# First pair's queries as 16-bit products with GpSimd's last splits rearranged, and the experts' biases as three 16-bit products

## The chip, the cores and the metric

The kernel runs on the 8 cores of one Trainium2 chip, each core on 4 of the 32 sequences, without any exchange between cores. The time is that of the slowest core, in microseconds of the device; runs of the kernel before gave 131.71, 131.80 and 131.95 us, the median is 131.8.

## The reference

Four residual blocks on `x` (32 sequences of 128 rows and 128 columns), each on the layer-normalised rows. The last two are those that the change touches.

```python
x = x + xattn0(layernorm(x), ctx)     # one head, the 32 largest scores kept of 128
x = x + ffn0(layernorm(x))            # 64 small networks of 16 hinges
xn = layernorm(layernorm(x)) * gamma + beta      # second attention, 16 heads of 64
q = xn @ w_q;  k, v = split(ctx @ w_kv)
x = x + (softmax(q * 64**-0.5 @ k.T) @ v @ w_out + b_out) * tanh(gate)
xn = layernorm(x)                     # experts, all 8 computed, 2 of 8 with a weight
g = top-2 of softmax(xn @ Wg + bg), normalised
h = gelu(xn @ W1[e] + b1[e]);  eo = h @ W2[e] + b2[e]
x = x + sum_e g[e] * eo[e]
```

The outputs are 32-bit. Where the kernel uses 16-bit products it writes each factor as a sum of an upper and a lower 16-bit number and adds three products: upper by upper, upper by lower, lower by upper.

## The kernel before, in words

A core holds its 4 sequences as 4 blocks of 128 rows and treats them as two pairs (256 columns). The order on each engine is written out by hand in the function of that engine; semaphores join them. There is no planner.

SyncE issues all transfers in a fixed order: inputs and first weights, then, once the first pair's scores are masked (`a_p`), the experts' weights, with the query weights `wq` behind the third expert.

GpSimd makes the split weights (`split_kv` for the second attention's keys and values, `split_steps` for the experts: scale, scale, lower part of W1, lower part of W2), the inverse standard deviations (`invert`), three bias additions to `x`, and in the second attention the normalisation of the probabilities (L393), 16 of them (two for each of 8 units; a unit is one sequence and 8 heads). Steps of the experts' splits are put between these normalisations by `go_on`.

ScalarE makes the upper parts of the experts' weights (`upper_w1`, `upper_w2`), copies results out of PSUM, and computes exponentials and gelus. VectorE makes maxima, reciprocals, copies, the hinges of the first feed-forward block, and the statistics of the layer norms.

Before the second attention, keys and values are made by 16 `fill` steps. Then TensorE makes the first pair's queries, 8 chunks of 128 columns, one 32-bit product each (L553), from `x32`, which ScalarE copies (L877). The second pair's queries come in four steps of two chunks (`queries_1`, L563) between the first units' scores (L584), transposes (L595) and products with the values (L609).

The experts run in 16 steps s = 8p + e (pair p, expert e). In step s TensorE does the first layer of step s + 2 (L632 to L634, 12 products), then the second layer of step s (L676 to L678, 24 products). ScalarE makes the gelus and the upper half of the hidden layer (L975), VectorE its lower half (`split_h`, L1259) and adds the weighted result (`combine`, L1275). In steps 1 and 9 TensorE transposes the gates of a pair, ScalarE copies them (`copy_gates`, L952), and in steps 2 and 10, between the first layer and the second, two 32-bit products with `b2e` give the gates' sum of the biases b2 (`expert_biases`, L707). VectorE adds it in steps 3 and 10 (L1281). VectorE's work in a step is written so:

```python
split_h(s + 2); combine(s); add_expert_biases(...)   # the last in s = 3 and s = 10
```

Of the kernel before, what the change touches and what calls it, by code (L numbers as in the profile page):

```python
# [26 lines left out]
P = 128  # L27
# [19 lines left out]
W2SCALE = 256  # L47
SCALE_A = P ** -0.5
# [31 lines left out]
def build(nc, t, out):  # L80
    with ExitStack() as ctx:
# [79 lines left out]
        wkhi, wklo, wvhi, wvlo = [w[:, EARLY, :].rearrange("p e n -> p (e n)") for w in (w1hi, w1lo, w2hi, w2lo)]  # L161
        spare = oT[:, 0].rearrange("p c n -> p (c n)").bitcast(F16)
# [20 lines left out]
        gT = sb("gT", [E, N])  # L183
# [7 lines left out]
        def pair(a, p):  # L191
# [10 lines left out]
        PT, PV, OUT = (4, 5), 6, 7  # L202
        L1, L2, GT, LOGITS, TURN_D = (0, 1, 2, 3), (4, 5), 6, 7, (1, 7)
# [3 lines left out]
            "ld_x", "ld_ctx", "ld_wa", "ld_wa2", "ld_rows", "ld_cols", "ld_b2e", "ld_wk", "ld_wv", "ld_wq", "ld_wo"))  # L207
        ctx_split, wk_split, wv_split = map(sem, ("ctx_split", "wk_split", "wv_split"))
# [22 lines left out]
            "d_b2a"))  # L231
        d_l1, d_g, d_hhi, d_hlo, d_l2, d_comb = map(sem, ("d_l1", "d_g", "d_hhi", "d_hlo", "d_l2", "d_comb"))
# [8 lines left out]
        E_C = E - 2  # L241
# [5 lines left out]
        def _(sp):  # L247
# [13 lines left out]
            sp.wait_ge(a_p, JP)  # L261
            load_expert(0)
            for e in range(1, 3):
                load_expert(e)
            sp.dma_start(wq[:, :], t["wq"]).then_inc(ld_wq, 16)
# [14 lines left out]
        def _(pool):  # L280
# [89 lines left out]
            invert(1, 1)  # L370
            add_bias(blk(rows, R_BOUT), 2 * J, bias_b)
# [4 lines left out]
            go_on(rest, 2)  # L376
# [6 lines left out]
            go_on(rest, 8)  # L383
            for u in range(2 * UNITS):
# [10 lines left out]
                if u <= 10:  # L395
                    go_on(rest, 1)
            pool.wait_ge(d_gate, 1)
# [8 lines left out]
        def _(pe):  # L406
# [136 lines left out]
            def queries(chunks):  # L543

                for c in chunks:

                    if c < 2:
                        pe.wait_ge(f_copy, NF - 1 + c)
                    elif c < 4:
                        pe.wait_ge(q_copy0, c - 1)  # L550
                    else:
                        pe.wait_ge(q_copy, c - 3)
                    pe.matmul(bank(FILL[c % 2])[:, 0:HALF], blk(wq, c), pair(x32, 0), start=True, stop=True).then_inc(q_mm, 1)  # L553

            def queries_1(d):

                if d < 2:

                    pe.wait_ge(q_copy0, d + 3)
                else:  # L560
                    pe.wait_ge(q_copy1, d - 1)
# [5 lines left out]
            def scores(n):  # L567
                j, g = divmod(n, 2)

                if n == 0:  # L570
                    pe.wait_ge(q_copy0, 2)
# [42 lines left out]
            def project(n):  # L614
                j, g = divmod(n, 2)
                pe.wait_ge(c_o, n + 1)
                if n == 0:
                    pe.wait_ge(ld_wo, 16)
# [784 lines left out]
```

## Time and profile before

| | |
|---|---|
| median of 3 runs | 131.8 us |
| the profiled execution, and its span | 132.03 us, 130.2 us |
| spans of the 8 cores | 129.2 to 130.2 us |
| mean granted TensorE clock of the cores | 0.999 to 1.000 |
| busy: TensorE, ScalarE, VectorE, GpSimd | 121.3 (93%), 104.4 (80%), 92.6 (71%), 69.0 us (53%) |
| chain that ended last: TensorE, GpSimd, VectorE, ScalarE, DMA | 64%, 11%, 8%, 7%, 4% |

The trace is of the slowest core in one execution. The stages follow each other: first attention to about 23 us, first feed-forward block to 33, queries from 36.8, second attention to 79, experts to 127.9, and the last store. The time of an execution has about 1.8 us around its span.

### The profile page before, as it was taken

Reading aid. Unit: us, or ns where it says so; the run is one execution under the profiler, and the core shown is the slowest. Engines: PE = TensorE matmul, PEld = TensorE weight load, DVE = VectorE, ACT = ScalarE, POOL = GpSimd, SP = SyncE. Lnnn points to the kernel's source line nnn. Section 1 sums busy time; section 2 is a strip of 40 time slices with the busy share of each in tenths; the row PEclk is TensorE's granted clock in tenths of the full one; section 3 lists DMA queues with packets and bytes.
Section 4 is the critical chain, followed back from the end, with each engine's and each line's share of the span. In section 5 each row is a group of like instructions: output and inputs, shape, how many; then the busy total and the mean of one; then the engine's idle time right before and its main releaser. Section 6 shows DMA issues by size and latency. Waiting matters only on the chain.

```text
span 130.2 us, 3279 instructions; the slowest of 8 cores (129.2 to 130.2 us)
## 1 busy us (share of the span) xinstructions
PE 121.3 (93%) x1164; PEld 93.9 (72%) x1164; DVE 92.6 (71%) x283; ACT 104.4 (80%) x296; POOL 69.0 (53%) x86
## 2 busy tenths in 40 slices
PE   6987999899999989889999979999999999999992
PEld 2355644465356657768888859999899999989992
DVE  0757998297742788748668885579888896656783
ACT  4158977998678882997988997899899989989940
POOL 0019896799579997999897460069580000000000
DMA  4892077999600000000000000000000000100001
GB/s 127 150 336 110 4 176 252 332 284 338 235 0 0 3 5 0 0 0 8 0 3 5 0 0 0 5 0 0 5 0 0 8 0 0 45 3 0 5 0 40
DMA packets 4352, 8.07 MB, mean 62 GB/s; under 512 B 616, under 2 KB 1392, under 8 KB 4336
## 3 DMA queue, kind: packets, MB, share of 16 engines
q1 hardware_dynamic: 4336, 7.86, 20.2%
q8 instruction: 9, 0.15, 0.5%
q14 instruction: 7, 0.06, 0.2%
HBM read 7.60 MB, written 0.26 MB: 60 GB/s over the span
## 4 chain that ended last, share of the span: by engine, by line
PE 64%; POOL 11%; DVE 8%; ACT 7%; DMA 4%; issue 3%; SPq 1%; DVEq 0%; POOLq 0%; ACTq 0%
POOL pr L393 6%; PE ps L676 6%; PE ps L632 6%; PE ps L678 6%; PE ps L677 5%; PE ps L633 5%; PE ps L634 5%; PE ps L626 5%; DMA ctxT_sb<-ctxT 4%; PE ps L609 4%; PE ps L595 4%; PE ps L584 3%; PE ps L553 3%; DVE ps L1105 2%; POOL w1lo L331 2%
## 5 line engine op out<-in xcount | busy, mean ns | idle before, releaser
L903 ACT ACTIVATE pr<-ps,nmax 128x128 f32<-128x128 f32 x64 | 22.6, 375 | 5.6 <-DVE nmax L1149 5.6
L1259 DVE TENSOR_TENSOR kT<-kT 128x1024 f16<-128x1024 f32 x10 | 14.0, 1402 | 7.1 <-ACT kT L975 7.1
L393 POOL TENSOR_TENSOR pr<-pr,prec 128x512 f32<-128x512 f32 x16 | 16.6, 1040 | 4.1 <-DVE prec L1157 3.9
L961 ACT ACTIVATE kT<-ps,cols_sb 128x256 f32<-128x256 f32 x44 | 17.2, 472 | 1.7 <-PE ps L634 1.6
L632 PE MATMUL ps<-xhi,w1hi 128*128 128x256 f16 x64 | 17.4, 273 | 0.0
L633 PE MATMUL ps<-xlo,w1hi 128*128 128x256 f16 x64 | 17.4, 272 | 0.0
L634 PE MATMUL ps<-xhi,w1lo 128*128 128x256 f16 x64 | 17.4, 272 | 0.0
L676 PE MATMUL ps<-w2hi,kT 128*128 128x128 f16 x88 | 15.3, 219 | 0.1
L677 PE MATMUL ps<-w2lo,kT 128*128 128x128 f16 x88 | 15.3, 219 | 0.0
L678 PE MATMUL ps<-w2hi,kT 128*128 128x128 f16 x88 | 15.3, 219 | 0.0
L1149 DVE TENSOR_REDUCE nmax<-ps 128x4 f32<-128x512 f32 x16 | 10.8, 677 | 5.8 <-PE ps L584 5.8
L1164 DVE COPY pts<-ps 128x512 f32<-128x512 f32 x16 | 11.0, 685 | 5.0 <-PE ps L595 5.0
L903 ACT ACTIVATION_READ_ACCUMULATOR pr<-ps,nmax 128x1 f32 x64 | 13.7, 214 | 0.0
L595 PE MATMUL ps<-wa_sb,pr 128*128 128x128 f32 x64 | 10.2, 282 | 2.2 <-POOL pr L393 2.2
L975 ACT ACTIVATE kT<-kT 128x1024 f16<-128x1024 f32 x11 | 11.6, 1057 | 0.7
L337 POOL TENSOR_TENSOR w2lo<-w2raw,w2hi 128x512 f16<-128x512 f32 x8 | 11.2, 1403 | 0.0
L595 PEld LDWEIGHTS ps<-wa_sb,pr 128*128 128x128 f32 x64 | 7.0, 141 | 4.5 <-POOL pr L393 3.7
L308 POOL TENSOR_SCALAR w2raw<-w2raw 128x512 f32<-128x512 f32 x8 | 5.0, 619 | 9.5 <-DVE gw L1320 8.3
L331 POOL TENSOR_TENSOR w1lo<-w1raw,w1hi 128x512 f16<-128x512 f32 x8 | 9.3, 1157 | 0.4 <-DVE xn L1016 0.4
L584 PE MATMUL ps<-kT,qT 64*128 64x128 f32 x128 | 9.3, 285 | 0.0
L584 PEld LDWEIGHTS ps<-kT,qT 64*128 64x128 f32 x128 | 7.8, 187 | 1.8 <-issue 1.8
L676 PEld LDWEIGHTS ps<-w2hi,kT 128*128 128x128 f16 x88 | 8.7, 99 | 0.5 <-issue 0.3
(163 smaller groups left out, 334.8 us busy)
## 6 DMA issues: line engine op xcount, KB each, us to landing
w1raw<-w SPq DMA_DIRECT2D x8, 256.0 KB, 7.8
w2raw<-w SPq DMA_DIRECT2D x8, 256.0 KB, 9.0
wk_sb<-wk SPq DMA_DIRECT2D x1, 512.0 KB, 6.5
wv_sb<-wv SPq DMA_DIRECT2D x1, 512.0 KB, 7.9
wq_sb<-wq SPq DMA_DIRECT2D x1, 512.0 KB, 7.2
wo_sb<-wo SPq DMA_DIRECT2D x1, 512.0 KB, 10.1
wa_sb<-wa SPq DMA_DIRECT2D x2, 192.0 KB, 5.2
rows_sb<-rows SPq DMA_DIRECT2D x1, 320.0 KB, 6.9
```

The lines of the kernel that those rows point to most:

```text
L393: pool.tensor_tensor(pv, pv, prec[:, u % 4, :].unsqueeze(2).to_broadcast([P, 4, P]), ALU.mult).then_inc(c_norm, 1)
L584: ins = pe.matmul(blk(bank(2 * (n % 2) + e), a), qT[r, 4 * g + a, P * j:P * (j + 1)], kT[r, 4 * g + a, P * j:P * (j + 1)], start=True, sto ...
L595: ins = pe.transpose(blk(bank(PT[u % 2]), a), blk(pr[:, u % 4, :], a), ident)
L632: pe.matmul(dst, wh, ah, start=True, stop=False)
L633: pe.matmul(dst, wh, al, start=False, stop=False)
L634: return pe.matmul(dst, wl, ah, start=False, stop=True)
L676: pe.matmul(result(s, i), hh, w2hi[:, e, w], start=(c == 0), stop=False)
L677: pe.matmul(result(s, i), hh, w2lo[:, e, w], start=False, stop=False)
L678: ins = pe.matmul(result(s, i), hl, w2hi[:, e, w], start=False, stop=(c == HC - 1))
L903: ins = act.activation(blk(pr[:, u % 4, :], a), blk(bank(u % 4), a), ACT.Exp, scale=-1.0, bias=nmax[:, u % 4, a:a + 1], accum_out=psums[:, ...
L961: act.activation(hid[s % 3][:, c, :], bank(L1[c])[:, 0:HALF], ACT.Gelu, scale=1.0 / W1SCALE, bias=cols[:, C_MB1 + k:C_MB1 + k + 1]).then_i ...
L1259: dve.tensor_tensor(hlo[s % 3], hid[s % 3], hhi[s % 3], ALU.subtract).then_inc(d_hlo, 1)
```

## The change

- The query weights are loaded ahead of the experts, scaled by 256 and split: the upper half by ScalarE in two instructions, in the places where it made expert 1's upper parts, the lower half by VectorE in two, after the second layer norm's rows and ahead of the hinges. They lie in the place of the last two experts' W1 (`wqhi`, `wqlo`).
- VectorE splits the first pair's `x32` in two instructions (`split_q`). TensorE makes each query chunk by three 16-bit products, two chunks to a bank (`QC`), and VectorE and ScalarE copy two chunks at a time.
- GpSimd waits for the lower half of the query weights before it adds `b_out` of the first feed-forward block. The steps of the experts' splits are shifted: none of expert 1 ahead of the inversions, 6 and not 8 behind them, 3 after the last normalisation. ScalarE's upper parts move one expert later, and five and not two of them stand in the loop of the second attention.
- On TensorE the second scores and the third come earlier; the last chunk pair of the second pair's queries is copied by ScalarE.
- The biases b2 and the gates are split too; `expert_biases` has six 16-bit products and stands one step later (3 and 11). GpSimd splits b2, and VectorE makes the lower part of the gates (`lower_gates`) in steps 2 and 10.

The diff, its main parts:

```diff
--- before.py
+++ after.py
@@ -159,6 +160,7 @@
+        wqhi, wqlo = wkhi, wklo
@@ -200,11 +205,13 @@
+        QC = (6, 7, 4, 2)
...
+        wq_hi, wq_lo, xq, xq_lo = map(sem, ("wq_hi", "wq_lo", "xq", "xq_lo"))
@@ -238,7 +246,7 @@
         K_1, K_2 = 2, 5
-        E_C = E - 2
+        E_C = E - 4
@@ -259,10 +267,10 @@
             sp.wait_ge(a_p, JP)
+            sp.dma_start(wq[:, :], t["wq"]).then_inc(ld_wq, 16)
...
-            sp.dma_start(wq[:, :], t["wq"]).then_inc(ld_wq, 16)
@@ -368,19 +376,19 @@
             invert(1, 1)
+            pool.wait_ge(wq_lo, 2)
...
-            go_on(rest, 2)
...
-            go_on(rest, 8)
+            go_on(rest, 6)
@@ -394,6 +402,13 @@
                     go_on(rest, 1)
+            go_on(rest, 3)
+            pool.wait_ge(ld_b2e, 16)
+            own.did(pool.tensor_scalar(b2e[:, :], b2e[:, :], float(B2SCALE), 0.0, ALU.mult, ALU.add))
+            own.after()
+            own.did(pool.tensor_scalar(b2hi[:, :], b2e[:, :], 1.0, 0.0, ALU.mult, ALU.add))
+            own.after()
+            pool.tensor_tensor(b2lo[:, :], b2e[:, :], b2hi[:, :], ALU.subtract).then_inc(b2_split, 1)
@@ -540,23 +555,30 @@
-            def queries(chunks):
-
-                for c in chunks:
-
-                    if c < 2:
-                        pe.wait_ge(f_copy, NF - 1 + c)
-                    elif c < 4:
-                        pe.wait_ge(q_copy0, c - 1)
-                    else:
-                        pe.wait_ge(q_copy, c - 3)
-                    pe.matmul(bank(FILL[c % 2])[:, 0:HALF], blk(wq, c), pair(x32, 0), start=True, stop=True).then_inc(q_mm, 1)
+            def query_pair(dst, d):
+                for i in range(2):
+                    c = 2 * d + i
+                    part = dst[:, HALF * i:HALF * (i + 1)]
+                    pe.matmul(part, blk(wqhi, c), pair(xhi, 0), start=True, stop=False)
+                    pe.matmul(part, blk(wqlo, c), pair(xhi, 0), start=False, stop=False)
+                    if c == 0:
+
+                        pe.wait_ge(xq_lo, 1)
+                    ins = pe.matmul(part, blk(wqhi, c), pair(xlo, 0), start=False, stop=True)
+                return ins
+
+            def queries(d):
+
+                if d < 2:
+                    pe.wait_ge(f_copy, NF - 1 + d)
+                query_pair(bank(QC[d]), d).then_inc(q_mm, 1)
             def queries_1(d):
-                if d < 2:
-
-                    pe.wait_ge(q_copy0, d + 3)
+                if d == 0:
+                    pe.wait_ge(q_copy0, 1)
+                elif d == 1:
+                    pe.wait_ge(q_copy, 1)
@@ -702,9 +724,11 @@
                 pe.wait_ge(d_gtc, p + 1)
-                pe.wait_ge(ld_b2e, 16)
+                pe.wait_ge(d_gtl, p + 1)
+                pe.wait_ge(b2_split, 1)
                 for i in range(JP):
-                    ins = pe.matmul(blk(bank(GT), i), blk(gT, JP * p + i), b2e[:, :], start=True, stop=True)
+                    j = JP * p + i
+                    ins = split_mm(blk(bank(GT), i), blk(ghi, j), blk(glo, j), b2hi[:, :], b2lo[:, :])
@@ -716,23 +740,28 @@
-            pe.wait_ge(xT_ok, 5)
-            pe.wait_ge(ld_wq, 16)
-            queries(range(2))
+            pe.wait_ge(xq, 1)
+            pe.wait_ge(wq_hi, 2)
+            pe.wait_ge(wq_lo, 2)
+            pe.wait_ge(x_b, 2)
+            queries(0)
+            queries(1)
             turn_x(2, 1, bank(TURN[1]))
-            queries(range(2, CH - 2))
+            queries(2)
+            queries(3)
             scores(0)
-            queries(range(CH - 2, CH))
+            scores(1)
             pe.wait_ge(xT_ok, 6)
             queries_1(0)
-            scores(1)
             queries_1(1)
             turn_p(0)
+            scores(2)
+            turn_p(1)
             queries_1(2)
-            turn_p(1)
             queries_1(3)
             for n in range(1, UNITS - 1):
-                scores(n + 1)
+                if n >= 2:
+                    scores(n + 1)
@@ -755,7 +784,7 @@
                     turn_gates(0)
-                elif s == 2:
+                elif s == 3:
@@ -763,7 +792,7 @@
                     turn_gates(1)
-                elif s == E + 2:
+                elif s == E + 3:
@@ -860,10 +889,15 @@
                 copy_fill(f)
+            def upper_wq(half):
+                part = slice(N * half, N * (half + 1))
+                act.wait_ge(ld_wq, 16)
+                act.activation(wqhi[:, part], wq[:, part], ACT.Copy, scale=float(WKVSCALE)).then_inc(wq_hi, 1)
+
             copy_x(1, 0)
-            upper_w1(1)
+            upper_wq(0)
             copy_x(1, 1)
-            upper_w2(1)
+            upper_wq(1)
@@ -877,12 +911,12 @@
+            upper_w1(1)
+            upper_w2(1)
+            copy_fill(10)
             upper_w1(2)
+            copy_fill(11)
             upper_w2(2)
-            copy_fill(10)
-            upper_w1(3)
-            copy_fill(11)
-            upper_w2(3)
@@ -917,24 +952,32 @@
+            upper_w1(3)
+            def copy_q1_last():
+                d = CH // 2 - 1
+                act.wait_ge(q_mm1, d + 1)
+                act.activation(qT[:, 2 * d:2 * d + 2, HALF:N], bank(FILL[d % 2]).rearrange("p (c n) -> p c n", n=HALF),
+                               ACT.Copy, scale=-SCALE_C).then_inc(q_copy, 1)
+
+            copy_q(1)
+            copy_x_c(1)
+            copy_q(3)
+            upper_w2(3)
             upper_w1(4)
-            upper_w2(4)
-            for c in range(2, CH - 2):
-                copy_q(c)
-                if c == 3:
-                    copy_x_c(1)
-            upper_w1(5)
-            upper_w2(5)
...
-                if 2 <= n < 2 + 2 * (E - 1 - E_C):
-                    e, half = divmod(n - 2, 2)
+                if n == 1:
+                    copy_q1_last()
+                    exps(2 * n + 3)
+                if 1 <= n <= 5:
+                    e, half = divmod(n, 2)
...
-                exps(2 * n + 3)
+                if n != 1:
+                    exps(2 * n + 3)
@@ -1091,6 +1134,11 @@
                 apply(p, 1)
+            for half in range(2):
+                part = slice(N * half, N * (half + 1))
+                dve.wait_ge(wq_hi, half + 1)
+                dve.scalar_tensor_tensor(wqlo[:, part], wq[:, part], float(WKVSCALE), wqhi[:, part], ALU.mult,
+                                         ALU.subtract).then_inc(wq_lo, 1)
@@ -1139,6 +1187,14 @@
+
+            def split_q():
+                dve.wait_ge(xT_ok, 5)
+                dve.tensor_copy(pair(xhi, 0), pair(x32, 0)).then_inc(xq, 1)
+                dve.wait_ge(xq, 1)
+                dve.tensor_tensor(pair(xlo, 0), pair(x32, 0), pair(xhi, 0), ALU.subtract).then_inc(xq_lo, 1)
+
+            split_q()
@@ -1192,27 +1249,28 @@
             copy_q0(0)
-            copy_q0(1)
+            copy_q0(2)
             maxima(0)
-            copy_q0(CH - 2)
             maxima(1)
-            copy_q0(CH - 1)
+            maxima(2)
+            reciprocal(0)
+            maxima(3)
             copy_q1(0)
-            reciprocal(0)
-            maxima(2)
             reciprocal(1)
-            maxima(3)
...
+            maxima(4)
+            copy_p(1)
+            maxima(5)
             copy_q1(2)
-            copy_p(1)
-            copy_q1(3)
+            reciprocal(3)
             steps = iter(())
             for n in range(1, UNITS - 2):
-                maxima(2 * n + 2)
-                reciprocal(2 * n + 1)
-                maxima(2 * n + 3)
+                if n >= 2:
+                    maxima(2 * n + 2)
+                    reciprocal(2 * n + 1)
+                    maxima(2 * n + 3)
@@ -1275,10 +1333,16 @@
+            def lower_gates(p):
+                dve.wait_ge(d_gtc, p + 1)
+                dve.scalar_tensor_tensor(pair(glo, p), bank(GT)[0:E, 0:HALF], float(W2SCALE), pair(ghi, p), ALU.mult,
+                                         ALU.subtract).then_inc(d_gtl, 1)
...
-                dve.tensor_tensor(pair(acc, p), pair(acc, p), bank(GT)[:, 0:HALF], ALU.add).then_inc(d_b2a, 1)
+                dve.scalar_tensor_tensor(pair(acc, p), bank(GT)[:, 0:HALF], 1.0 / B2SCALE, pair(acc, p), ALU.mult,
+                                         ALU.add).then_inc(d_b2a, 1)
@@ -1336,6 +1400,10 @@
                     go_on(steps, 0)
+                if s == 2:
+                    lower_gates(0)
+                elif s == E + 2:
+                    lower_gates(1)
@@ -1344,7 +1412,7 @@
                     gates(1)
-                elif s == E + 2:
+                elif s == E + 3:
```

VectorE in the experts, steps 2 and 3 of the kernel before; 128x1024 is the split of a hidden layer, vA the running result of the combine, d_b2 the biases' product:

```order
L1259 TENSOR_TENSOR kT<-kT 128x1024 [waits d_l2,d_hhi]
L1275 SCALAR_TENSOR_TENSOR vA<-ps,gw,vA 128x128 [waits d_l2,d_comb]
L1275 SCALAR_TENSOR_TENSOR vA<-ps,gw,vA 128x128 [waits d_l2]
L1259 TENSOR_TENSOR vC<-vC 128x1024 [waits d_l2,d_hhi]
L1275 SCALAR_TENSOR_TENSOR vA<-ps,gw,vA 128x128 [waits d_l2,d_comb]
L1275 SCALAR_TENSOR_TENSOR vA<-ps,gw,vA 128x128 [waits d_l2]
L1281 TENSOR_TENSOR vA<-vA,ps 128x256 [waits d_comb,d_b2]
L1259 TENSOR_TENSOR kT<-kT 128x1024 [waits d_l2,d_hhi,d_b2a]
```

The same place in the changed kernel; glo is the lower part of the gates, d_gtc their upper part:

```order
L1317 TENSOR_TENSOR kT<-kT 128x1024 [waits d_l2,d_hhi]
L1333 SCALAR_TENSOR_TENSOR vA<-ps,gw,vA 128x128 [waits d_l2,d_comb]
L1333 SCALAR_TENSOR_TENSOR vA<-ps,gw,vA 128x128 [waits d_l2]
L1338 SCALAR_TENSOR_TENSOR glo<-ps,ghi 8x256 [waits d_gtc]
L1317 TENSOR_TENSOR vC<-vC 128x1024 [waits d_l2,d_hhi]
L1333 SCALAR_TENSOR_TENSOR vA<-ps,gw,vA 128x128 [waits d_l2,d_comb]
L1333 SCALAR_TENSOR_TENSOR vA<-ps,gw,vA 128x128 [waits d_l2]
L1344 SCALAR_TENSOR_TENSOR vA<-ps,vA 128x256 [waits d_comb,d_b2]
```

The instruction on glo stands behind the split of step 4 and both combines of step 2, and ahead of the split of step 5. The number of instructions ahead of the biases' addition is one more.

TensorE in the experts, from the last chunk of the first layer of expert 4 to the second layer of step 2, before; b2e and gT are the biases and the gates:

```order
L632 MATMUL ps<-xhi,w1hi 128x256 [waits d_g]
L633 MATMUL ps<-xlo,w1hi 128x256
L634 MATMUL ps<-xhi,w1lo 128x256
L707 MATMUL ps<-b2e_sb,gT 128x128 [waits ld_b2e,d_gtc]
L707 MATMUL ps<-b2e_sb,gT 128x128
L676 MATMUL ps<-w2hi,vC 128x128 [waits d_comb,d_hlo,d_hhi]
L677 MATMUL ps<-w2lo,vC 128x128
```

And in the changed kernel, from the last chunk of the first layer of expert 5 to the second layer of step 3; d_gtl is the semaphore of VectorE's new instruction:

```order
L654 MATMUL ps<-xhi,w1hi 128x256 [waits d_g]
L655 MATMUL ps<-xlo,w1hi 128x256
L656 MATMUL ps<-xhi,w1lo 128x256
L654 MATMUL ps<-b2hi,ghi 128x128 [waits b2_split,d_gtl,d_gtc]
L655 MATMUL ps<-b2lo,ghi 128x128
L656 MATMUL ps<-b2hi,glo 128x128
L654 MATMUL ps<-b2hi,ghi 128x128
L655 MATMUL ps<-b2lo,ghi 128x128
L656 MATMUL ps<-b2hi,glo 128x128
L698 MATMUL ps<-w2hi,kT 128x128 [waits d_comb,d_hlo,d_hhi]
```

The biases stand one first layer and one second layer later, are six and not two, and wait for three semaphores, one of them VectorE's.

GpSimd ahead of the queries, from the lower parts of expert 0 to the first step behind the normalised rows, before:

```order
L331 TENSOR_TENSOR w1lo<-w1raw,w1hi 128x512 [waits pool_own]
L337 TENSOR_TENSOR w2lo<-w2raw,w2hi 128x512 [waits pool_own]
L305 TENSOR_SCALAR w1raw<-w1raw 128x512 [waits e_hi,ld_e1]
L308 TENSOR_SCALAR w2raw<-w2raw 128x512
L300 TENSOR_SCALAR var<-mv 128x2 [waits var_d]
L302 TENSOR_TENSOR rstd<-var,power 128x2 [waits pool_own]
L300 TENSOR_SCALAR var<-mv 128x2 [waits var_d]
L302 TENSOR_TENSOR rstd<-var,power 128x2 [waits pool_own]
L380 TENSOR_SCALAR boC<-rows_sb,tgate 128x128 [waits tg_ok]
L331 TENSOR_TENSOR w1lo<-w1raw,w1hi 128x512 [waits pool_own,xn_ok]
```

And in the changed kernel:

```order
L339 TENSOR_TENSOR w1lo<-w1raw,w1hi 128x512 [waits pool_own]
L345 TENSOR_TENSOR w2lo<-w2raw,w2hi 128x512 [waits pool_own]
L308 TENSOR_SCALAR var<-mv 128x2 [waits var_d]
L310 TENSOR_TENSOR rstd<-var,power 128x2 [waits pool_own]
L308 TENSOR_SCALAR var<-mv 128x2 [waits var_d]
L310 TENSOR_TENSOR rstd<-var,power 128x2 [waits pool_own]
L388 TENSOR_SCALAR boC<-rows_sb,tgate 128x128 [waits tg_ok]
L313 TENSOR_SCALAR w1raw<-w1raw 128x512 [waits e_hi,ld_e1,xn_ok]
L316 TENSOR_SCALAR w2raw<-w2raw 128x512
```

The two steps of expert 1 that stood ahead of the inversions (var, rstd) stand behind them.

## Rows read from the trace of the kernel before

**Rows 1.** Stretches: length, engines' busy us (instructions), PEclk, DMA share, GB/s
```profile
36.80:41.70 4.90, 4.83 (x31) 3.25 (x32) 1.35 (x5) 4.12 (x10) 4.49 (x7) 1.00 0.00 0
41.70:53.30 11.60, 10.46 (x86) 7.71 (x86) 9.45 (x20) 7.95 (x42) 10.64 (x13) 1.00 0.01 2
53.30:58.20 4.90, 4.47 (x50) 3.60 (x49) 2.82 (x6) 4.62 (x22) 4.90 (x5) 1.00 0.00 0
...
79.20:127.90 48.70, 48.57 (x632) 45.10 (x629) 36.72 (x92) 42.36 (x86) 10.13 (x9) 1.00 0.02 5
```

**Rows 2.** The chain that ended last: start, length, engine, tile, line
```profile
40.54 1.14 PE ps L584 x16
...
56.56 1.00 POOL pr L393
...
57.61 0.66 PE ps L595 x4
...
92.04 0.64 PE ps L707 x4
```

**Rows 3.** Timeline of TensorE, the queries (x8: two records for each product)
```profile
38.24 2.30 PE L553 MATMUL ps<-x,wq_sb 128*128 128x256 f32 x8
```

**Rows 4.** Timeline ahead of the queries: start, length, engine, line, idle before
```profile
23.94 1.27 POOL L355 TENSOR_TENSOR x_res<-x_res,rows_sb 128x512 f32<-128x512 f32 x1 [0.72 <-DVE xn L1016]
...
24.56 0.62 ACT L802 ACTIVATE w2hi<-w2raw 128x512 f16<-128x512 f32 x1
...
25.84 1.00 DVE L1105 TENSOR_SCALAR ps<-ps,cols_sb,negc 128x256 f32<-128x256 f32 x2 [1.97 <-PE ps L520]
...
31.16 1.16 POOL L337 TENSOR_TENSOR w2lo<-w2raw,w2hi 128x512 f16<-128x512 f32 x1
...
33.81 0.19 POOL L300 TENSOR_SCALAR var<-mv 128x2 f32<-128x2 f32 x1 [0.34 <-DVE mv L994]
...
36.21 0.56 ACT L877 ACTIVATE x<-ps,cols_sb 128x256 f32<-128x256 f32 x1
```

**Rows 5.** By line, one VectorE subtraction of 128x512: ns min/median/max
```profile
L1043 DVE TENSOR_TENSOR oT<-ctxT_sb,oT x1: 692/692/692, 8.7 to 8.7; 128x512 f16<-128x512 f32 x1
```

**Rows 6.** Timeline, ScalarE and GpSimd in the second attention
```profile
51.45 0.37 ACT L903 ACTIVATE pr<-ps,nmax 128x128 f32<-128x128 f32 x1 [2.73 <-DVE nmax L1149]
...
51.58 1.04 POOL L393 TENSOR_TENSOR pr<-pr,prec 128x512 f32<-128x512 f32 x1 [0.86 <-DVE prec L1157]
```

**Rows 7.** Timeline of TensorE in the experts: starts of first and second layers
```profile
93.96 0.27 PE L632 MATMUL ps<-xhi,w1hi 128*128 128x256 f16 x1
...
95.27 0.22 PE L676 MATMUL ps<-w2hi,kT 128*128 128x128 f16 x1
...
116.82 0.27 PE L632 MATMUL ps<-xhi,w1hi 128*128 128x256 f16 x1
...
118.13 0.22 PE L676 MATMUL ps<-w2hi,vC 128*128 128x128 f16 x1
...
119.47 0.27 PE L632 MATMUL ps<-xhi,w1hi 128*128 128x256 f16 x1
```

**Rows 8.** Timeline in the experts: VectorE, then GpSimd
```profile
94.11 2.07 DVE L1259 TENSOR_TENSOR kT<-kT 128x1024 f16<-128x1024 f32 x1 [0.32 <-ACT kT L975]
...
96.11 0.59 DVE L1275 SCALAR_TENSOR_TENSOR vA<-ps,gw,vA 128x128 f32<-128x128 f32 x2
...
117.04 1.23 DVE L1259 TENSOR_TENSOR kT<-kT 128x1024 f16<-128x1024 f32 x1 [1.37 <-ACT kT L975]
...
118.18 0.60 DVE L1275 SCALAR_TENSOR_TENSOR vA<-ps,gw,vA 128x128 f32<-128x128 f32 x2
...
93.95 1.15 POOL L331 TENSOR_TENSOR w1lo<-w1raw,w1hi 128x512 f16<-128x512 f32 x1
95.06 2.14 POOL L337 TENSOR_TENSOR w2lo<-w2raw,w2hi 128x512 f16<-128x512 f32 x1
```

**Rows 9.** By line, VectorE's addition of the biases
```profile
L1281 DVE TENSOR_TENSOR vA<-vA,ps x2: 422/422/422, 99.1 to 118.9; 128x256 f32<-128x256 f32 x2
```

More of the change, by code:

```diff
@@ L47 @@
 W2SCALE = 256
+B2SCALE = 256
 SCALE_A = P ** -0.5
@@ L182, in build @@
         gw = sb("gw", [P, J, E])
-        gT = sb("gT", [E, N])
+        ghi = sb("ghi", [E, N], F16)
+        glo = sb("glo", [E, N], F16)
+        b2hi = sb("b2hi", [E, P], F16)
+        b2lo = sb("b2lo", [E, P], F16)
         acc = vA
@@ L231, in build @@
             "d_b2a"))
+        d_gtl, b2_split = map(sem, ("d_gtl", "b2_split"))
         d_l1, d_g, d_hhi, d_hlo, d_l2, d_comb = map(sem, ("d_l1", "d_g", "d_hhi", "d_hlo", "d_l2", "d_comb"))
@@ L568, in scores @@
                 j, g = divmod(n, 2)
-                if n == 0:
-                    pe.wait_ge(q_copy0, 2)
-                    pe.wait_ge(q_copy, CH // 2 - 2)
-                elif n == 1:
-                    pe.wait_ge(q_copy, CH - 4)
-                    pe.wait_ge(q_copy0, 4)
+                if n < 2:
+                    pe.wait_ge(q_copy0, n + 1)
+                    pe.wait_ge(q_copy, n + 1)
                 elif n == 2 * JP:
-                    pe.wait_ge(q_copy1, CH // 2)
+                    pe.wait_ge(q_copy1, CH // 2 - 1)
+                    pe.wait_ge(q_copy, 3)
                 if n >= 2:
@@ L604, in values @@
                 else:
-                    pe.wait_ge(q_copy1, CH // 2)
+                    pe.wait_ge(q_copy1, CH // 2 - 1)
                 for a in range(4):
@@ L618, in project @@
                     pe.wait_ge(ld_wo, 16)
+                    pe.wait_ge(q_copy, 3)
                 if j >= 1 and g == 0:
@@ L890, in _, with copy_q @@
             copy_fill(15)
-            def copy_q(c):
-                act.wait_ge(q_mm, c + 1)
-                act.activation(qT[:, c, 0:HALF], bank(FILL[c % 2])[:, 0:HALF], ACT.Copy, scale=-SCALE_C).then_inc(q_copy, 1)
+            def copy_q(d):
+                act.wait_ge(q_mm, d + 1)
+                act.activation(qT[:, 2 * d:2 * d + 2, 0:HALF], bank(QC[d]).rearrange("p (c n) -> p c n", n=HALF), ACT.Copy,
+                               scale=-SCALE_C / WKVSCALE).then_inc(q_copy, 1)
             def exps(u):
@@ L951, in copy_gates @@
                 act.wait_ge(d_gt, p + 1)
-                act.activation(pair(gT, p), bank(GT)[0:E, 0:HALF], ACT.Copy, scale=float(W2SCALE)).then_inc(d_gtc, 1)
+                act.activation(pair(ghi, p), bank(GT)[0:E, 0:HALF], ACT.Copy, scale=float(W2SCALE)).then_inc(d_gtc, 1)
             for s in range(STEPS):
@@ L1164, in copy_p, with copy_q0 @@
                 dve.tensor_copy(pts[:, u % 4, :], bank(PT[u % 2])).then_inc(c_tc, 1)
-            def copy_q0(c):
-                dve.wait_ge(q_mm, c + 1)
-                dve.tensor_scalar(qT[:, c, 0:HALF], bank(FILL[c % 2])[:, 0:HALF], -SCALE_C, None, ALU.mult).then_inc(q_copy0, 1)
+            def copy_q0(d):
+                dve.wait_ge(q_mm, d + 1)
+                dve.tensor_scalar(qT[:, 2 * d:2 * d + 2, 0:HALF], bank(QC[d]).rearrange("p (c n) -> p c n", n=HALF),
+                                  -SCALE_C / WKVSCALE, None, ALU.mult).then_inc(q_copy0, 1)
             def copy_q1(d):
```

## The prediction

> **What bounds the kernel now.** I read the chain of waits first, then the table of stretches, then the timeline of the two places that the change touches. The table [rows 1] has four stretches: the first pair's queries (36.8 to 41.7 us), the head of the second attention (41.7 to 53.3 and 53.3 to 58.2) and the experts (79.2 to 127.9). TensorE is busy 4.83 of 4.90, 10.46 of 11.60, 4.47 of 4.90 and 48.57 of 48.70 us. So the experts are TensorE's own: whatever makes it wait there is added to the end, and whatever is taken off it is gained. In the head of the second attention it waits 1.14 + 0.43 = 1.57 us, and the chain of waits says for whom: it runs there over GpSimd's normalisations (L393), up to 56.56, and goes back to TensorE with the transposes at 57.61 [rows 2]. The reader should see there a chain that changes engines: a saving on TensorE before 57.61 counts only as far as GpSimd also comes earlier. The granted clock is 1.00 in every one of these stretches, the higher of the two levels (2.4 GHz).
>
> **The change part by part.**
>
> *Queries of the first pair.* Eight 32-bit products become 24 products of 16 bits. Four of the old ones took 2.30 us, 0.575 each [rows 3]. A first layer of an expert is 12 products of the new form (128x256, 16-bit): 118.13 - 116.82 = 1.31 us, 0.109 each [rows 7]. A chunk goes from 0.575 to 0.327, eight chunks save 8 x 0.248 = 2.0 us of TensorE.
>
> *What they need first.* VectorE must make the weights' lower half, two instructions of 128x512. The nearest row is the same subtraction for the context, 0.69 us [rows 5]. The second one waits for ScalarE's second half, in the place of the instruction that ended at 24.56 + 0.62 = 25.18 [rows 4], so it ends near 25.9; VectorE's hinge chain began at 25.84 [rows 4]: +0.1 us on the path, at most 0.7 if ScalarE were late. The weights' transfer now heads the queue that starts when the first scores are masked, ahead of the experts, so it lands earlier than expert 1's weights, which ScalarE read in this same place without waiting; I cost it at nothing, and a late landing would move the hinge chain by as much.
>
> GpSimd now waits for these two instructions before the bias add that began at 23.94 and so begins near 26.0. Its work up to the end of expert 0's split took 31.16 + 1.16 - 23.94 = 8.38 us without a gap and now ends at 34.4. The inversion at 33.81 was taken when its variances were ready [rows 4]; it comes 0.6 us later. Behind it stand the normalisation, two transposes and ScalarE's copy at 36.21 [rows 4]. That copy was queued behind another copy on ScalarE until that moment, which swallows some of it: I take +0.2 us, with 0 and 0.6 as ends. The two steps of expert 1 that stood before this inversion are gone from there, which is why it is not 1.8 us.
>
> Then VectorE splits the queries' input: two instructions of 128x256, for which the row of that size shows 0.42 [rows 9]. The first is fully on the path, the second less the two products (0.22) that can go ahead of it: +0.42 + 0.20 = +0.6 us. Together the first scores come at +0.1 + 0.2 + 0.6 = +0.9 against six chunks and now eight: 6 x 0.575 = 3.45 becomes 8 x 0.327 = 2.62, -0.8. So they come about when they came, +0.1.
>
> *The order behind them.* The last two chunks (1.15 us) no longer stand between the first and second scores, and scores of unit 2 move ahead of two query products. ScalarE sat idle for 2.73 us before the exponentials at 51.45 and GpSimd 0.86 before the normalisation at 51.58 [rows 6]; both are released earlier now. Step by step with the durations above I get unit 1's last reciprocal at 50.3 (it waits in VectorE's queue behind a query copy, whose product comes after the second transposes). GpSimd's normalisation moves from 51.58 to 50.3, and from there it works without a gap to the one at 56.56 [rows 2], so the transposes at 57.61 come at 56.3 to 56.4. I take -1.2 us for this stage with everything before it. The ends: no gain, if GpSimd's later start keeps the chain where it was; and -2.6 us, the missing chunks and all of TensorE's 1.57 us of waits less the 0.1 at the front. ScalarE gets a step of splitting in three more rounds of the loop; each took about half a microsecond of a gap that it has there anyway, I cost them at nothing, 0.1 if the last round has no gap.
>
> *The experts' biases.* Before, two 32-bit products for each pair stand in the chain with 0.64 us [rows 2], twice. Now six 16-bit products of 128x128. A second layer has 24 of these in 119.47 - 118.13 = 1.34 us, 0.056 each [rows 7], so 0.33. That would give 2 x 0.31 = 0.6 us. But the products now wait for VectorE's new instruction, the gates' lower half, and VectorE reaches it only behind two others: the split of the hidden layer two steps on, and the combine of the step. The order in the section on the change shows both queues. Behind the waiting product stands all of TensorE's work: the second layer of step 3, and everything after.
>
> First pair: TensorE is at the biases when the first layer of expert 5 is done: 95.27 less the 0.64 that is no longer ahead of it [rows 7], 94.63. VectorE's split began at 94.11, released by ScalarE, took until 96.1 instead of 95.3, and the combine took 0.59 from 96.11 [rows 8]. These do not depend on the biases' old place, as the layer that feeds ScalarE came before it. The new instruction then takes about 0.42 [rows 9]. With the split as short as the one at 117.04 (1.23, [rows 8]) it ends at 96.25, with the split as it was at 97.1. TensorE goes on then, 0.33 of products, and the second layer that began at 95.27 begins at 96.6 to 97.5: +1.4 to +2.2. I take +1.7: GpSimd's row at 93.95 lasts until 95.1, and that is when the split really began (its 2.07 is 1.0 of waiting and 1.1 of work, and GpSimd's next, at 95.06, took 2.14 instead of about 1.16, [rows 8]). In the new order GpSimd has a shorter instruction (half a microsecond) at that point, so half of the waiting should stay.
>
> The page "GPSIMD Engine Reference" of the Trainium skill, section 1 (Specifications), says that GpSimd shares its SBUF interfaces with VectorE and that instructions with two SBUF inputs contend. The rows just named agree. By it the first pair would lose the +1.7, without it +1.4.
>
> Second pair: TensorE is there at 118.13 - 0.64 = 117.49 [rows 7]. The split began at 117.04, the combine at 118.18 for 0.60 [rows 8], the new instruction ends at 119.2, and 0.33 of products follow: the layer of 118.13 begins at 119.55, +1.4. GpSimd is idle there, so I see no spread beyond 1.2 to 1.6.
>
> VectorE's new instruction itself and the biases' addition one step later hide beside TensorE. GpSimd's three small instructions on the biases fall where it waited for the gates.
>
> *Sum.* The profiled execution has 132.03 us, 130.2 of span and 1.8 around it, and lies 0.2 above the median of 131.8. -1.2 + 1.7 + 1.4 = +1.9: 133.9 on that execution, 133.7 on the median.
>
> **The rivals.**
>
> 1. *The gates' lower half is ready in time.* Place: the wait ahead of the biases. If VectorE finished it before 94.63 and 117.49, nothing would be lost: 131.8 - 1.2 - 0.6 = 130.0. For it: the gates themselves are copied by ScalarE long before. Against it: the split alone starts at 94.11 and 117.04, and VectorE takes its queue in order. 0.08.
> 2. *The attention gives all that it can.* -2.6, and both stalls at their low ends, +1.4 + 1.2: 131.8, no change. For it: 2 us of products do go. Against it: GpSimd's chain. 0.10.
> 3. *The attention gives nothing.* GpSimd's 2 us at the front go through: 131.8 + 3.1 = 134.9. For it: its inversion at 33.81 was on time to the tenth. 0.15.
> 4. *The clock falls in the stalls.* No row shows TensorE idle for nearly 2 us. If the granted clock went to the lower level, the matmuls until it rises would take twice as long; a step of two layers is 2.65 us (119.47 - 116.82, [rows 7]), so one step at the lower level in one stall makes 136.4. Against it: 1.00 in all stretches, with shorter waits. 0.05.
>
> **How the numbers follow.** The forecast has 0.62 and a range of its own of 132.5 to 134.9 (stalls of 2.6 with a gain of 1.9, to stalls of 3.8 with a gain of 0.7). To hold 8 in 10 I take in rivals 2 and 3 and half a microsecond around them: 131.3 to 135.4. What a measurement of this kernel can tell from no change is about 0.2%, 0.26 us. Slower: the forecast, rivals 3 and 4, less 0.01 for the forecast's low tail: 0.81. Faster: rival 1 and half of rival 2: 0.13. Within it: the other half and that tail, 0.06.
>
> **What would show it.** In the changed kernel: two idle times of TensorE in the experts, each ahead of the first biases' product, released by VectorE's new line, of 1.6 and 1.7 us; the second layers after them shifted by about as much. The transposes of unit 2's second half (57.61) about 1.2 us earlier, and the first scores within 0.3 of 40.54 [rows 2]. Query chunks of 0.33 us. The prediction is wrong if TensorE has no such idle time, or if the experts' stretch is not 2.5 us or more longer.

## The result: 135.1 us, slower, and the profile after

The changed kernel took 135.11 us (135.07 to 135.16) beside 131.88 us for the kernel before on the same chip: a ratio of 1.024, 95% interval 1.022 to 1.026. The direction held, and so did the wide range (131.3 to 135.4); the forecast's own range ended at 134.9. The forecast of 133.7 us was 1.4 us short, and one thing makes that up: on some cores TensorE's clock fell behind a wait.

The page of the profile after, its rows of forty slices for TensorE and its clock:

```profile
PE   6998999899889789899999799999499999987992
PEclk9999999999999999999999999999869999999999
```

The span and mean granted clock of two of its cores:

```profile
core 1: 131.4 us, clock 1.000
core 5: 133.3 us, clock 0.987
```

Before, all cores had 0.999 or 1.000. Now cores 2, 5, 6 and 7 have 0.987 and spans of 132.9 to 133.3 us; the other four have 1.000 and 130.8 to 131.4. Other executions show the same two groups with other cores in them, and as the time is the slowest core's, it is the same in all.

The chain that ended last (start, length, engine, tile, line), on core 5:

```profile
22.06 0.20 POOL var L308
...
25.02 0.70 DVE w1lo L1140
...
25.79 1.27 POOL x_res L363
...
34.24 0.20 POOL var L308
...
36.27 0.57 ACT x L911
...
40.47 1.14 PE ps L605 x16
...
50.08 1.04 POOL pr L401
...
55.05 1.01 POOL pr L401
56.11 0.66 PE ps L616 x4
...
93.18 1.91 issue
95.09 0.21 PE ps L654
...
119.35 1.38 issue
120.73 0.21 PE ps L654
```

These answer to [rows 2, 4, 6]. The two traces are 0.19 us apart even ahead of the change, so I count from GpSimd's last inversion there (22.06, the layer norm of the first feed-forward block). In the chain of the kernel before it stands here:

```profile
22.25 0.20 POOL var L300
```

From there ScalarE's copy of the queries' input comes 0.25 later than before (36.27 against 36.21 as they stand), the first scores 0.12 later (40.47 against 40.54), and the transposes 1.31 earlier (56.11 against 57.61). Then TensorE stands still twice, 1.91 and 1.38 us, ahead of the biases' first product. "issue" is what the view calls a wait whose release it cannot attribute; the timelines of VectorE and TensorE tell it. VectorE and GpSimd on core 5 at the first of these waits:

```profile
92.61 1.53 DVE L1317 TENSOR_TENSOR kT<-kT 128x1024 f16<-128x1024 f32 x1 [0.31 <-ACT kT L1018]
94.07 0.59 DVE L1333 SCALAR_TENSOR_TENSOR vA<-ps,gw,vA 128x128 f32<-128x128 f32 x2
94.59 0.40 DVE L1338 SCALAR_TENSOR_TENSOR glo<-ps,ghi 8x256 f16<-8x256 f32 x1
...
92.45 0.62 POOL L316 TENSOR_SCALAR w2raw<-w2raw 128x512 f32<-128x512 f32 x1
93.04 2.12 POOL L339 TENSOR_TENSOR w1lo<-w1raw,w1hi 128x512 f16<-128x512 f32 x1
```

The gates' lower half (L1338) stands in VectorE's queue behind the hidden layer's split and the combine, ends at 94.99, and the product follows at 95.09. TensorE around both waits:

```profile
92.91 0.27 PE L656 MATMUL ps<-xhi,w1lo 128*128 128x256 f16 x1
95.09 0.21 PE L654 MATMUL ps<-b2hi,ghi 8*128 8x128 f16 x1 [1.91 <-issue]
...
95.52 0.23 PE L698 MATMUL ps<-w2hi,kT 128*128 128x128 f16 x1
...
119.08 0.27 PE L656 MATMUL ps<-xhi,w1lo 128*128 128x256 f16 x1
120.73 0.21 PE L654 MATMUL ps<-b2hi,ghi 8*128 8x128 f16 x1 [1.38 <-issue]
...
121.15 0.23 PE L698 MATMUL ps<-w2hi,vC 128*128 128x128 f16 x1
```

From the last product of one layer to the first of the next are 2.61 and 2.07 us; less the usual spacing of 0.11 and the 0.64 that the 32-bit biases took before [rows 2], the biases cost a net 1.86 and 1.32. What follows the first wait, by stretch (as [rows 1]), core 1 and then core 5:

```profile
95.00:102.00 7.00, 7.00 (x102) 6.63 (x100) 4.97 (x9) 4.70 (x11) 0.95 (x1) 1.00 0.00 0
...
95.00:102.00 7.00, 6.91 (x74) 6.32 (x75) 3.30 (x5) 3.12 (x8) 1.27 (x2) 0.76 0.00 0
```

TensorE is busy throughout on both, but core 5 starts 74 products to core 1's 102, at a mean clock of 0.76: 7.0 x 0.24 = 1.7 us lost. Within it are stretches at the lower level (1.2 GHz), where first-layer products start 0.22 us apart and not 0.11.

### The profile page after: what moved, and what is told of

Its sections match the earlier page's. It is cut to its first block, busy times and chain, and to the rows that moved or that the text cites. A ratio compares the mean times of both kernels' runs of the same rounds, so it can differ in the third digit from the quotient of the medians.

```text
span 133.3 us, 3312 instructions; the slowest of 8 cores (130.8 to 133.3 us)
## 1 busy us (share of the span) xinstructions
PE 121.1 (91%) x1176; PEld 94.7 (71%) x1176; DVE 94.2 (71%) x286; ACT 105.8 (79%) x297; POOL 70.0 (53%) x89
## 4 chain that ended last, share of the span: by engine, by line
PE 61%; POOL 18%; ACT 8%; issue 6%; DVE 5%; DVEq 0%; POOLq 0%; ACTq 0%
PE ps L698 6%; PE ps L654 6%; POOL pr L401 6%; PE ps L700 6%; PE ps L699 6%; PE ps L655 6%; PE ps L656 6%; PE ps L463 5%; PE ps L648 4%; PE ps L605 3%; ACT pr L938 3%; PE ps L630 3%; PE ps L616 3%; POOL w1lo L339 3%; POOL x_res L363 2%
## 5 line engine op out<-in xcount | busy, mean ns | idle before, releaser
L1317 DVE TENSOR_TENSOR kT<-kT 128x1024 f16<-128x1024 f32 x10 | 12.9, 1294 | 9.0 <-ACT kT L1018 9.0
L698 PE MATMUL ps<-w2hi,kT 128*128 128x128 f16 x88 | 16.2, 226 | 0.1
L700 PE MATMUL ps<-w2hi,kT 128*128 128x128 f16 x88 | 16.3, 226 | 0.0
L699 PE MATMUL ps<-w2lo,kT 128*128 128x128 f16 x88 | 16.3, 226 | 0.0
L938 ACT ACTIVATION_READ_ACCUMULATOR pr<-ps,nmax 128x1 f32 x64 | 14.7, 230 | 0.0
L339 POOL TENSOR_TENSOR w1lo<-w1raw,w1hi 128x512 f16<-128x512 f32 x8 | 11.2, 1398 | 0.0
L345 POOL TENSOR_TENSOR w2lo<-w2raw,w2hi 128x512 f16<-128x512 f32 x8 | 10.3, 1291 | 0.0
L1333 DVE SCALAR_TENSOR_TENSOR vA<-ps,gw,vA 128x128 f32<-128x128 f32 x28 | 8.5, 343 | 1.8 <-PE ps L700 1.8
L1317 DVE TENSOR_TENSOR vC<-vC 128x1024 f16<-128x1024 f32 x5 | 7.0, 1406 | 3.6 <-ACT vC L1018 3.6
L1004 ACT ACTIVATE vC<-ps,cols_sb 128x256 f32<-128x256 f32 x20 | 7.8, 473 | 1.9 <-PE ps L656 1.9
```

Of the source, the lines that this page charges most:

```text
L339: pool.tensor_tensor(w1lo[:, e, :], w1raw[:, e, :], w1hi[:, e, :], ALU.subtract)
L698: pe.matmul(result(s, i), hh, w2hi[:, e, w], start=(c == 0), stop=False)
L699: pe.matmul(result(s, i), hh, w2lo[:, e, w], start=False, stop=False)
L700: ins = pe.matmul(result(s, i), hl, w2hi[:, e, w], start=False, stop=(c == HC - 1))
L938: ins = act.activation(blk(pr[:, u % 4, :], a), blk(bank(u % 4), a), ACT.Exp, scale=-1.0, bias=nmax[:, u % 4, a:a + 1], accum_out=psums[:, ...
L1004: act.activation(hid[s % 3][:, c, :], bank(L1[c])[:, 0:HALF], ACT.Gelu, scale=1.0 / W1SCALE, bias=cols[:, C_MB1 + k:C_MB1 + k + 1]).then_i ...
```

## The experiments

All times are medians; the kernel before took 131.92, 132.21 and 132.28 us beside the three sets, so ratios serve across sets.

### The two parts apart

**Queries alone**: the changed kernel with the experts' biases as before.

```diff
-                    ins = split_mm(blk(bank(GT), i), blk(ghi, j), blk(glo, j), b2hi[:, :], b2lo[:, :])
+                    ins = pe.matmul(blk(bank(GT), i), blk(gT, JP * p + i), b2e[:, :], start=True, stop=True)
...
-                elif s == 3:
+                elif s == 2:
                     expert_biases(0)
...
```

> The queries and the order around them alone; the biases as 32-bit products in steps 2 and 10, as in the kernel before. Theory (the attention gives about what its transposes show in the changed kernel, 58.20 to 56.76 in the start of unit 4's scores; all the loss lies in the experts' waits and in the clock behind them): 131.9 - 1.4 = 130.5 us, no idle time of TensorE ahead of the biases, granted clock 1.00. Rival (the second attention gives its gain back before its end): 131.9 us.

130.69 us, ratio 0.992 (0.990 to 0.994). The part with the queries, its new order included, is a gain of 1.2 us; the loss is all in the biases.

**Biases alone**: that part of the change put into the kernel before.

> The biases alone on the kernel before: split gates and biases, six 16-bit products in steps 3 and 11. Theory: both waits of TensorE come without the queries' change, 131.9 + 1.7 + 1.4 = 135.0 us on a core whose clock stays, and where the clock falls behind the first wait on some core, 1.7 to 1.8 more, 136.7 us. Rival (the waits come from the rearranged GpSimd steps): 131.3 us, no waits.

138.83 us, ratio 1.053 (1.051 to 1.055), 2.1 above even the figure with a fallen clock. The two waits in the chain:

```profile
94.47 2.45 issue
...
121.18 1.66 issue
```

The timeline of GpSimd and of VectorE at the first of them:

```profile
93.74 1.16 POOL L336 TENSOR_TENSOR w1lo<-w1raw,w1hi 128x512 f16<-128x512 f32 x1
...
93.90 2.07 DVE L1272 TENSOR_TENSOR kT<-kT 128x1024 f16<-128x1024 f32 x1 [0.32 <-ACT kT L988]
```

And the slowest of the cores:

```profile
core 7: 137.0 us, clock 0.975
```

Here GpSimd's two-input split begins just ahead of VectorE's, as before the change [rows 8], and VectorE's takes the full 2.07: 0.54 more than the 1.53 above, and the first wait is 0.54 longer. The second is longer by 0.28, as VectorE's split, released by ScalarE, begins only 0.51 before TensorE comes (120.67 to 121.18), and 0.79 in the changed kernel (118.56 to 119.35); why ScalarE is later there stays open. On the slowest core the clock falls behind both waits: a mean of 0.76 from 97 to 104 us and of 0.72 from 123 to 129. 131.9 + 2.45 + 1.66, less 2 x 0.2 for the shorter products, and 2 x 1.7 for the clock give 139.0.

### The wait and the clock

**The gates' lower half one step earlier**, so that it is ready when TensorE comes:

```diff
-                if s == 2:
+                if s == 1:
                     lower_gates(0)
-                elif s == E + 2:
+                elif s == E + 1:
                     lower_gates(1)
```

> The changed kernel with the lower part of the gates one step earlier on VectorE (steps 1 and 9, behind the combine there). Theory: TensorE finds it done, no idle time ahead of the biases, and their 16-bit products save 0.3 each: 0.6 below the queries alone, 129.9 us; granted clock 1.00 on all cores. Rival (VectorE has no room there, the wait only moves to ScalarE's copy or to the split of the hidden layer): 131 us or more.

130.39 us, ratio 0.989 (0.987 to 0.991); the clock is 1.00 on all cores and neither wait is left. It beats both kernels. Beside the 32-bit biases of the first experiment it gains 0.3 and not 0.6. Six products hold TensorE 0.42 until the next layer (120.73 to 121.15 above), so 2 x 0.2 could be had, and the ranges of the two overlap.

**TensorE kept busy in the first wait**, with 16 products into a bank that nobody reads; all else as changed:

```diff
                 elif s == 3:
+                    pe.wait_ge(x_c, J)
+                    pe.wait_ge(d_lgs, 1)
+                    for k in range(16):
+                        pe.matmul(bank(LOGITS)[:, 0:HALF], w1hi[:, 5, 0:P], pair(xhi, 0), start=True, stop=True)
                     expert_biases(0)
```

> The changed kernel with 16 products of 128x256 in 16 bits added on TensorE ahead of the first wait, into a bank that nobody reads any more; 16 x 0.109 = 1.7 us of the 1.9 us wait. Theory (the clock falls because TensorE stands still there): granted clock 1.00 on all cores and 135.1 - 1.7 = 133.4 us. Rival (the clock falls for another reason, at this place or by chance): 0.987 on some cores as in the changed kernel, and 135.1 us.

133.82 us, ratio 1.015 (1.014 to 1.017). TensorE's timeline at that place, then the stretch behind it:

```profile
93.11 1.91 PE L791 MATMUL ps<-xhi,w1hi 128*128 128x256 f16 x16
95.19 0.21 PE L654 MATMUL ps<-b2hi,ghi 8*128 8x128 f16 x1 [0.17 <-issue]
```

```profile
95.40:102.00 6.60, 6.60 (x95) 6.22 (x93) 4.57 (x7) 4.36 (x10) 0.97 (x1) 1.00 0.01 2
```

The biases start no earlier, yet the clock stays at 1.00 on all cores of all four executions and 1.3 us come back, of 1.7 expected. So the standstill itself lowered the clock, and the waits without the clock give what the forecast had, 133.7.

**One wait at a time**: early gates for one pair, late ones for the other.

> Only the first pair's biases wait for the late lower gates; the second pair's gates are split early, as in e3_gates_early. Theory (the waits add up one by one, and the clock falls after the first alone): 130.4 + 1.9 (the first standstill) + 1.7 (TensorE at the lower clock behind it, on some cores, so on the slowest) = 134.0 us, with some cores at a mean clock of 0.987 and others at 1.00. Rival (it takes both waits to lose so much, or the first is hidden in part once the second is gone): 132.3 us or less.

133.85 us, ratio 1.013 (1.007 to 1.018); the clock fell on 2 to 6 cores of each execution.

> Only the second pair's biases wait. Theory (a standstill of 1.4 us costs itself and leaves the clock alone): 130.4 + 1.4 = 131.8 us, a mean clock of 1.00 on all cores. Rival (the clock falls after any of the two standstills, and only escaped in the changed kernel because it had fallen before): 133.5 us, with some cores at 0.987. Second rival (the end is set by the last combination and the output's normalization, so that part of the standstill is hidden): 131.0 us.

132.15 us, ratio 0.999 (0.996 to 1.002): the early gates' 0.989 and 1.4 us. The clock kept its 1.00, but for one core in ten executions, about as often as elsewhere without any such wait. The standstills add up one by one, and of these two only the longer one brings the clock down.

### Where the gain in the attention comes from

**32-bit queries in the new order**: early gates, but the first pair's queries as eight 32-bit products again, without the splits of `wq` and `x`. It was run in two sets, the second time beside the early gates again.

```diff
-                    pe.matmul(part, blk(wqhi, c), pair(xhi, 0), start=True, stop=False)
...
+                    ins = pe.matmul(part, blk(wq, c), pair(x32, 0), start=True, stop=True)
```

> Early gates as in e3_gates_early, the new order of TensorE's stream and of the loads, but the first pair's queries as 32-bit products again, without the splits of wq and x and without GpSimd's wait. Theory (products and splits nearly cancel up to the first scores, which now stand behind all eight chunks and not behind six; the gain comes from the order and from the 2.0 us less of products together): first scores 0.8 us later than in e3_gates_early, 131.2 us. Rival A (the products are the whole gain): 2.0 us later, 132.4 us. Rival B (the order is the whole gain, since GpSimd's normalizations bound the attention): 130.4 us, no change.

> The kernel of e3_gates_early again, beside the three others of this set on one chip. Theory (the gain in attention is that of the order): 130.4 us, within 0.2 us of e12_queries_32_again. Rival (the 16-bit products carry a part that the scatter of the earlier sets hid): 0.5 to 0.8 us faster than e12_queries_32_again.

> The kernel of e7_queries_32 again. Theory: its first scores stood 0.1 us later than those of e3_gates_early, counted from the second normalization of the block before, so 130.5 us. Rival: 131.0 us or more.

130.63 us (ratio 0.987, 0.983 to 0.991) in the first set. In the second 130.69 with 32-bit products and 130.71 with 16-bit ones. The theory of 131.2 us fell, and the rival that the order is the whole gain held. The chains of the second set, first with 16-bit and then with 32-bit products:

```profile
22.34 0.20 POOL var L308
...
36.56 0.57 ACT x L911
...
40.76 1.14 PE ps L605 x16
...
56.40 0.66 PE ps L616 x4
```

```profile
22.41 0.20 POOL var L308
...
36.47 0.46 ACT x L902
36.97 2.00 PE ps L561 x8
...
39.19 1.73 PE ps L561 x8
40.91 1.14 PE ps L599 x16
...
56.56 0.66 PE ps L610 x4
```

From the end of ScalarE's copy of the input to the first scores are 3.63 and 3.98 us: the 16-bit products bring 0.35 there. Eight 32-bit chunks take 3.73 us, 0.47 each and not the 0.575 of [rows 3]: before, TensorE's weight loads for the queries waited 0.6 us in all for copies out of two banks, and with four banks and copies of two chunks none does. Sixteen-bit chunks at 0.33 save 1.1 of these 3.73, and the split of the input takes 0.74 of that back.

Ahead of the copy the weights' splits take 0.27 more: from the inversion at 22.34 and 22.41 to the copy's end are 14.79 and 14.52 us. With 16-bit products the chain runs there over the weights' lower half and GpSimd's bias addition that waits for it, as in the changed kernel (25.02 and 25.79 above). That leaves 0.08 us for the 16-bit products, too little to show in the times. From the first scores to the transposes are 15.64 and 15.65 us, and 17.07 before [rows 2]: that 1.4 us is the new order, together with the rearranged copies and splits, which both runs have and which were not taken apart.

**GpSimd without its wait** for the lower half of `wq`, early gates:

```diff
-    pool.wait_ge(wq_lo, 2)
     add_bias(blk(rows, R_BOUT), 2 * J, bias_b)
```

> As e3_gates_early without GpSimd's wait for the lower half of wq. Theory (the wait holds GpSimd up by about 0.4 us ahead of the inversion, and the third block's statistics are bound by it): inversion 0.4 us earlier, 130.2 us. Rival A (GpSimd's splits then run beside VectorE's lower half of wq, which comes later for it and with it the queries): 130.7 us. Rival B (the inversion isn't on the path): 130.4 us.

131.14 us, ratio 0.993 (0.990 to 0.997), beside 0.989 and 0.990 of the early gates with the wait. The intervals touch, but the trace agrees with the medians: the first scores come 19.00 us behind the inversion ahead of the change (22.23 to 41.23) and not 18.42 (22.34 to 40.76). So the theory fell and rival A held. VectorE's split by line (ns min/median/max, first and last start) with the wait, then without it, then GpSimd's timeline without it:

```profile
L1140 DVE SCALAR_TENSOR_TENSOR w1lo<-wq_sb,w1hi x2: 693/693/693, 24.4 to 25.3; 128x512 f16<-128x512 f32 x2
```

```profile
L1139 DVE SCALAR_TENSOR_TENSOR w1lo<-wq_sb,w1hi x2: 1091/1286/1481, 24.3 to 25.7; 128x512 f16<-128x512 f32 x2
```

```profile
25.16 1.05 POOL L295 TENSOR_SCALAR wv_sb<-wv_sb 128x512 f32<-128x512 f32 x1
26.29 0.93 POOL L297 TENSOR_SCALAR w2hi<-wv_sb 128x512 f16<-128x512 f32 x1
```

Side by side the two splits take 2.57 us and not 1.39, GpSimd's single-input instructions 1.05 and 0.93 and not 0.62, and VectorE's hinges begin 0.9 later. GpSimd, done early, then stands idle for 1.61 us until VectorE's statistics let it make the inversion.

**Scores ahead of the last queries**, an attempt at a better version: unit 0's scores before the last two chunks, whose copy ScalarE makes after unit 0's first exponentials; once with 16-bit and once with 32-bit products.

```diff
             queries(2)
+            scores(0)
             queries(3)
-            scores(0)
             scores(1)
...
-            copy_q(3)
             upper_w2(3)
             upper_w1(4)
             exps(0)
+            copy_q(3)
             exps(1)
```

> As e3_gates_early, but unit 0's scores stand ahead of the last two chunks of queries, and ScalarE copies these after unit 0's first exponentials. Theory (the path runs from the first scores to the first normalization on GpSimd): scores 0.66 us earlier, less what the copy then takes from the second exponentials; 130.0 us, range 129.7 to 130.4. Rival (unit 1's scores, which then come 0.7 us later, are what GpSimd waits for): 130.4 to 131.0 us.

> The same move on e7_queries_32: the two chunks that now stand behind the scores are 0.93 us of 32-bit products. Theory: scores 0.9 us earlier and half of it kept, 130.0 us. Rival (unit 1's scores come too late): 130.6 to 131.2 us.

133.13 and 132.80 us, ratios 1.006 (1.004 to 1.009) and 1.004 (1.001 to 1.007): over 2 us lost against the early gates (130.71 and 130.69), more than either rival allowed. The chain with 16-bit products, then its next stretch:

```profile
42.16 1.51 ACT pr L938 x8
43.67 0.49 ACT qT L929
44.16 0.14 issue
44.30 1.69 PE ps L605 x15
```

```profile
44.30:48.30 4.00, 4.00 (x22) 3.39 (x23) 1.57 (x4) 2.82 (x17) 1.43 (x2) 0.57 0.02 4
```

The copy waits behind the exponentials in ScalarE's queue, unit 1's scores come at 44.30, and TensorE stands still for 2.13 us before them (1.8 with 32-bit products). The clock falls on seven of eight cores of this execution and on two to five in the others, this time in the attention, with a mean of 0.57 in these 4 us. It is the same fault at another place: a product queued behind an engine that has something else to do first.

## Why the prediction was right, and where it was short

*The wait of TensorE for the lower gates* is what the forecast rests on, and it is what happened. Net costs of +1.7 and +1.4 were forecast, +1.86 and +1.32 measured. The section on what would show it named idle times of 1.6 and 1.7 us; the first figure did not fit its own term (96.97 - 0.33 - 94.63 = 2.0), and the chain has 1.91 and 1.38. The products were put at 0.33 and hold TensorE for 0.42.

*Half of the waiting on GpSimd stays.* The split took 1.53, between the 1.23 of the free one and the 2.07 before [rows 8]: 0.30 of 0.84, a third. The rows show who waits: GpSimd's two-input instruction began after VectorE's and took 2.12 and not 1.16. In the run of the biases alone it began before, took 1.16, and VectorE's took 2.07. The page "GPSIMD Engine Reference" of the Trainium skill, section 1 (Specifications), names VectorE's instructions with two SBUF inputs as ones that contend with GpSimd. The traces agree: VectorE's split has two, and beside such a split even GpSimd's single-input instructions ran 0.3 to 0.4 longer.

*First scores at +0.1* came out, and so did the terms ahead of them, counted from the inversion ahead of the change: the hinge chain was not delayed (25.64 and 25.84, 3.58 and 3.59 behind it), the later inversion came 0.62 later (forecast 0.6), the copy 0.25 (0.2), the first scores 0.12. The input's two instructions took 0.30 and 0.44 instead of 0.42 each. The term of six against eight chunks stands too, but its reason does not: 0.575 a chunk contained waits for banks, so the products' saving of 2.0 us was about 1.1 (8 x (0.47 - 0.33)), of which the splits of the input and the weights left 0.08. The new order would have given nearly all of it alone.

*The stage's gain of 1.2* was 1.31 by the same count, and 1.2 in the run of the queries alone; GpSimd's normalisation at 50.08 is 50.27 on the times of the trace before, forecast 50.3. The cause named, what stands behind the first scores, is confirmed by the 32-bit run. Together 131.9 - 1.3 + 3.2 = 133.8: the forecast had 133.7, and the run with the busy wait has 133.8.

*The step that failed* is rival 4, given 0.05: the clock. Its argument against was a granted clock of 1.00 in all stretches "with shorter waits", but the longest standstill in the trace before, once TensorE is at work, is 0.77 us, so the rows held nothing against a fall behind a wait of nearly 2 us. It was priced at a whole step at the lower level, +2.65; it cost 1.7 on the cores that it hit. And since the time is the slowest core's, it is enough that one of eight is hit. That 135.1 still lies in the wide range is luck: rival 3 and half a microsecond around it carried the range to 135.4, while the clock's 136.4 stood outside. Rivals 1 to 3 did not occur: the gates were not in time, the attention gave neither all nor nothing.

## What to carry to other kernels

A product that waits for another engine holds back everything behind it, so a new operand has to be placed by what stands ahead of it in its producer's queue; moved one step up, the same instruction cost nothing. A standstill of TensorE can cost itself and nearly as much again through the clock, on any one core of eight: here about 1.7 us, on some cores, behind standstills of 1.7 to 2.5, and no more often than without a standstill behind 1.38. Price it so wherever the trace has no equally long wait at full clock. Count two traces from a common instruction ahead of the change before reading a difference of a few tenths. When a part with new arithmetic and a new order gains, run the order alone before the arithmetic gets the credit.

## What the runs showed of the hardware

TensorE's granted clock behind a standstill, counted over all executions of a kernel (a core counts where its mean is 0.987 or less):

| standstill of TensorE | where | cores whose clock fell |
|---|---|---|
| under 0.8 us | kernel before, beside the three sets | 4 of 440 |
| 1.38 us | experts, second pair alone | 1 of 80 |
| 1.8 us | attention, 32-bit queries, scores first | 34 of 96 |
| 1.91 us | experts, first pair alone | 18 of 32 |
| 1.91 and 1.38 us | changed kernel | 22 of 48 |
| 2.13 us | attention, scores first | 46 of 96 |
| 2.45 and 1.66 us | biases alone | 27 of 32, 11 of them to 0.975 |
| the 1.91 us filled with products | experts | 0 of 32 |

The same wait leaves the clock alone on one core and lowers it on the next, with other cores hit in each execution. What decides it on a given core stays open: no run here tells. The page "TensorE: Matmul & The Clock Gate" of the Trainium skill, Part 1, says that the lower clock is the default and that activity releases it; the run with the filled wait agrees, at 1.00 on all cores.
